# Constants of an attention and feed-forward kernel filled at other times, and the order of TensorE's attention cycle changed

## The edit

Three things change. On GpSimd the fill of the key rows' ones for the second group (`maximum_ones(1)`) goes from behind the second inverse root to a place before the first; the fill of `zeros` goes between the two roots; all other constants of `more_constants` go behind the last chunk of the front, just ahead of the copies of the values for attention. The waits of the sync engine follow: the store of `zeros` waits for 7 constants in place of 23, and a wait for all 23 stands ahead of the loads of attention's later rows. On TensorE a step of attention is ordered two units, half of the products, two units, half of the products, in place of three units, half, one unit, half.

```diff
-        BLOCKS_MADE, ALL_MADE = 5, 23
+        BLOCKS_MADE, ZEROS_MADE, ALL_MADE = 5, 7, 23
...
-            sp.wait_ge(consts, ALL_MADE)
+            sp.wait_ge(consts, ZEROS_MADE)
             sp.dma_start(shift_d.rearrange("n g j r t -> (n g j r t)").rearrange("(p f) -> p f", p=P),
                          zeros[:, :]).then_inc(shift_zeroed, 16)
...
+            sp.wait_ge(consts, ALL_MADE)
             between = [small_weights, vectors, outer_weights, biases, lambda: inner_weights(0), lambda: inner_weights(1)]
...
             def more_constants():
-                const(pool.memset(zeros[:, :], 0.0))
                 for p in range(NP):
...
             maximum_ones(0)
+            maximum_ones(1)
             chunk_root(0, 0)
+            const(pool.memset(zeros[:, :], 0.0))
+            assert made[0] == ZEROS_MADE
             chunk_root(1, 1)
-            pool.wait_ge(ln_x.rstd_ready, 2)
-            maximum_ones(1)
-            more_constants()
...
             for c in range(CHUNKS):
                 chunk(B - 1, c, True)
 
+            more_constants()
             pool.wait_ge(v_copied, U * B * CHUNKS)
...
                     scores(n, JH * m, first)
                     scores(n, JH * m + 1, first)
-                    scores(n, JH * m + 2, first)
                     if behind:
                         products(*behind, 0, first)
+                    scores(n, JH * m + 2, first)
                     scores(n, JH * m + 3, first)
                     if behind:
                         products(*behind, 1, first)
```

## The program it belongs to

```python
def attn(x):                                   # 16 heads of 16
    xd = (x @ W_down).reshape(b, t, h, s)
    keys    = einsum('bthk,hik->bthi', xd, tokeys) * s ** -0.25
    queries = einsum('bthk,hik->bthi', xd, toqueries) * s ** -0.25
    values  = einsum('bthk,hik->bthi', xd, tovalues)
    attn = softmax(einsum('bqhs,bkhs->bhqk', queries, keys))
    return einsum('bhqk,bkhs->bqhs', attn, values).reshape(b, t, e) @ W_unify + b_unify

def ffn(x):                                    # 9 paths, one chosen for each token
    xm = mix(x)                                # three neighbouring tokens, weighted
    h = einsum('bsd,pdm->bspm', xm, W1) + b1
    paths = einsum('bspm,pmd->bspd', h, W2) + b2
    idx = argmax(tanh(xm @ Wo1 + bo1) @ Wo2 + bo2)
    return layernorm(x + paths[idx]) * gamma + beta

x = x + layernorm(attn(layernorm(x)))
x = x + layernorm(ffn(layernorm(x)))
```

## Where the time went without the edit

| what | value |
|---|---|
| median of three runs | 853.99 us |
| the profiled execution: time / span | 861.34 us / 859.6 us |
| PE busy | 761.3 us (89%) |
| ACT busy | 600.6 us (70%) |
| DVE busy | 337.8 us (39%) |
| POOL busy | 103.6 us (12%) |
| exponentials, L594 | 512, 471.2 us busy, idle before them 13.8 us |
| score matmuls, L1204 | 4096, 292.8 us busy |
| product matmuls, L1220 | 2048, 268.2 us busy |
| clock granted to TensorE, mean | 0.968 |

### Its profile

One profiled execution on the slowest core, in us unless ns is written; L12 is line 12 of the kernel. 1 busy time (PEld: TensorE's weight loads), 2 busy tenths in 40 slices (PEclk: granted clock), 3 DMA queues, 4 the chain that ended last, 5 costly groups with the idle time before them and its releaser, 6 DMA issues.

```text
span 859.6 us, 18457 instructions
## 1 busy us (share of the span) xinstructions
PE 761.3 (89%) x7294; PEld 345.8 (40%) x7294; DVE 337.8 (39%) x829; ACT 600.6 (70%) x743; POOL 103.6 (12%) x122
## 2 busy tenths in 40 slices
PE   4898879989999999999999999998879978989780
PEld 2554433333333333333333333333764835656270
DVE  7997731011011011101100110112864979795864
ACT  1553479979999999999999999997044253261211
POOL 5432210000000000000000000001100113130223
PEclk9998989999999999999999999999989999999995
DMA  4476465472565366326623641500000001000011
GB/s 146 156 137 205 149 145 68 51 94 39 73 74 66 37 70 74 47 28 75 73 33 42 74 61 25 63 0 1 0 1 0 1 1 49 1 25 25 0 50 49
DMA packets 43917, 49.62 MB, mean 58 GB/s; under 512 B 9333, under 2 KB 31294, under 8 KB 43878
## 3 DMA queue, kind: packets, MB, share of 16 engines
q1 hardware_dynamic: 42742, 48.81, 33.8%
q10 hardware_dynamic: 1136, 0.31, 0.2%
HBM read 31.93 MB, written 17.17 MB: 57 GB/s over the span
## 4 chain that ended last, share of the span: by engine, by line
PE 64%; DVE 15%; ACT 9%; issue 6%; DMA 2%; SPq 1%; POOL 1%; POOLq 0%; DVEq 0%; ACTq 0%
PE psum L1204 25%; PE psum L1220 23%; ACT region L594 8%; PE psum L1337 5%; PE psum L1310 3%; DMA qk_parts<-comb 2%; DVE region L945 2%; PE psum L1260 2%; PE psum L1129 2%; PE psum L1283 1%; DVE region L1009 1%; PE psum L1141 1%; DVE comb L764 1%; POOL ln_v_rstd L443 1%; DVE ln_t_stats L706 1%
## 5 line engine op out<-in xcount | busy, mean ns | idle before, releaser
L594 ACT ACTIVATE region<-psum 128x1024 f32<-128x1024 f32 x512 | 471.2, 1214 | 13.8 <-PE psum L1204 13.8
L1204 PE MATMUL psum<-region 99*32 99x512 bf16 x4096 | 292.8, 383 | 13.4 <-ACT region L594 7.6
L1220 PE MATMUL psum<-region 128*32 128x512 f32 x2048 | 268.2, 594 | 3.0 <-issue 2.8
L1204 PEld LDWEIGHTS psum<-region 99*32 99x32 bf16 x4096 | 98.0, 95 | 265.1 <-issue 120.9
L860 DVE STREAM_TRANSPOSE region<-psum 128x512 f32<-128x512 f32 x32 | 23.0, 717 | 432.7 <-PE psum L1220 432.6
L1220 PEld LDWEIGHTS psum<-region 128*32 128x32 f32 x2048 | 63.0, 110 | 59.0 <-issue 7.8
L1310 PE MATMUL psum<-region,w 128*128 128x512 f32 x128 | 67.4, 652 | 14.6 <-DVE vall L980 14.6
L1337 PE MATMUL psum<-w,vall 128*128 128x256 f32 x320 | 71.0, 380 | 0.0
L1337 PEld LDWEIGHTS psum<-w,vall 128*128 128x128 f32 x320 | 60.6, 190 | 9.8 <-issue 1.4
L486 POOL COPY region<-vall 128x512 f32 (+1 forms) x16 | 9.8, 617 | 418.7 <-PE psum L1220 418.7
L653 ACT CAST region<-psum 128x512 bf16<-128x512 f32 x32 | 18.3, 585 | 43.0 <-PE psum L1326 43.0
(11 more groups left out here) (132 smaller groups left out, 629.0 us busy)
## 6 DMA issues: line engine op xcount, KB each, us to landing
region<-qk_parts SPq DMA_DIRECT2D x192, 128.0 KB
qk_parts<-comb SPq DMA_DIRECT2D x48, 256.0 KB, 3.1
xall<-in_L_attn_x SPq DMA_DIRECT2D x8, 512.0 KB, 3.4
out<-region SPq DMA_DIRECT2D x8, 512.0 KB, 2.9
w<-in_L_ffn_W SPq DMA_DIRECT2D x1, 512.0 KB
w<-in_L_ffn_W SPq DMA_DIRECT2D x2, 256.0 KB
shift_parts<-zeros SPq DMA_DIRECT2D x1, 384.0 KB, 2.3
region<-shift_parts SPq DMA_DIRECT2D x14, 24.0 KB
```

Of the source, the lines that this page charges most:

```text
L594: act.activation(probs[:, s % PROBS, :], bank(2 * SLOT[s], 2), ACT.Exp, scale=SCALE).then_inc(exp_done, 1)
L1204: ins = pe.matmul(bank(2 * SLOT[s] + c)[strip:strip + 32, :], krows[g][0:ROWS, j, kt * P + strip:kt * P + strip + 32], qrows[g][0:ROWS, j, ...
L1220: ins = pe.matmul(bank(6 + c)[j * 32:(j + 1) * 32, :], vst[g][:, kt, j, :], probs[:, (m * JH + j) % PROBS, c * CHUNK:(c + 1) * CHUNK], sta ...
```

## Expected

VectorE was taken to lead the front's chain of waits and ScalarE to pace attention. From 853.99 us, 2.5 us for the front and 3.2 us for attention came off, giving 848.3 us, range 844.5 to 855.0.

## On the chip

Change in run time: -0.49%.

The kernel after the change takes 852.97 us (median of 12 runs, 849.61 to 854.90), the kernel before 857.75 us (median of 12, 852.14 to 860.80). The ratio is 0.9951 with a 95% interval of 0.9927 to 0.9975: about 4.2 us faster (2.1 to 6.3). The forecast was 848.3 us from a base of 853.99 us, a ratio of 0.9933.

The account below looks back on a forecast made before the run.

Parts of the forecast that it names:

- ScalarE sets the pace: In attention: ScalarE bounds the steps, at about 0.92 us an exponential and 3.67 us a step.
- it idles at the pairs' ends: In attention: ScalarE idles only where pairs meet, 0.45 us, because the third unit's shared slot holds the products behind it.
- The size was 3.2 us: In attention: the new order closes seven gaps of 0.45 us between pairs, gaining 3.2 us.
- the steady pace would hold: Elsewhere in attention: the loop through products, unit and exponentials takes 3.57 us, just under the step's 3.67 us.
- The feared loss of 0.2 us a step: Attention's 128 steps: exposed weight loads lengthen the loop, costing 12.8 us, for 861.1 us; slower by over 0.5% had chance 0.16.
- the front, where 2.5 us were counted: In the front: moving the long fill saves 3.0 us on VectorE's chain to the first stores, counted as 2.5 us.
- 1.4 us was forecast: In the front: the moved fill of zeros stretches the first chunk's normalisation by about its own 1.41 us.
- the 4.4 us freed on the second chunk: In the front: the second normalisation, freed from the GpSimd fills, falls from 5.78 to 1.38 us.
- the danger: In the front: the moved long fill may hold up VectorE's work ahead of the statistics, losing at most 3.51 us.
- 4.4 us freed less 1.4 lost: In the front: gain on the second normalisation less the stretch of the first leaves 3.0 us, which should carry through.
- the small constants behind the front would be hidden: Behind the front: the moved small constants should be hidden ahead of attention's first products; no size given.

## Review

### Why the prediction was right on attention's mechanism and wrong on the front

The main cause of the measured gain is the new order at the last step of each of attention's eight pairs. There the third score unit takes the slot of the unit two places before it, where elsewhere it is three; in the old order the first half of the products stood behind that unit's wait, and the work that feeds the next exponentials came late. With the order changed alone the kernel ran at 0.9958 of the time before (0.9929 to 0.9986), and with it changed in that one step of 16 at 0.9957 (0.9924 to 0.9991). In the traces attention, without an unrelated pause early in its second pair, took 474.6 and 474.7 us in the two kernels with the old order and 469.4 to 469.8 us in all four that have the new order at the pair's end, about 5 us less. By the runs with the order alone the gain is 1.2 to 6.1 us, which holds these 5.

The prediction had three steps on attention.
- That ScalarE sets the pace, and that it idles at the pairs' ends, was right, as was the reason. That it idles only there was not: in the profile of the kernel before it also paused for 4.99 us early in the second pair, and this pause does not follow the order.
- The size was 3.2 us (seven times the two idle gaps of 0.18 and 0.27 us) and should have been about 5. Idle time alone does not hold the loss: a pair took 59.33 us, where 64 exponentials at 0.917 us take 58.68, so 0.65 us was lost from each pair to the next; the last pair's end adds a gap of 0.18 us and its restart. An exponential standing alone shows 1.02 us, while one in a stream costs 0.917, so each gap also costs about 0.1 us for the restart. The pitch from pair to pair has both in it.
- That the steady pace would hold, because a loop of 3.57 us fits under a step of 3.67, was right: the step after the change is still 3.67 us, and with the order alone all 512 exponentials follow each other without a gap at 0.917 us each. The feared loss of 0.2 us a step did not come.

The step that failed is the front, where 2.5 us were counted, because VectorE was taken to lead the chain of waits, so that time freed on it would carry through to the first stores. The fills acted on the two normalisations as forecast: with the long fill moved away, the second fell from 5.78 to 1.38 us, and the fill of zeros lengthened the first from 1.38 to 2.41 us (1.4 us was forecast, 1.03 came). But the first remainder, VectorE's first subtraction on the way to the stores, came at 25.95 us against 24.69: 1.26 us later, not sooner.

One reason is that the 4.4 us freed on the second chunk were mostly not on the path. TensorE was busy with the first chunk's projections until 15.46 + 5.93 = 21.39 us and waited only 0.69 us for the second normalisation. After the change it does not wait there at all, but the first chunk now reaches it 15.28 - 12.81 = 2.47 us late, and the second is transposed from 23.27 us on in place of 22.08. Its timeline in the kernel before, and then in the kernel after (transposes of the first chunk, projections, transposes of the second):

```profile
12.81 1.97 PE L1116 MATMUL psum<-ident,region 128*128 128x128 f32 x8 [3.27 <-DVE region L750]
15.46 5.93 PE L1129 MATMUL psum<-region,wdown 128*128 128x512 f32 x8 [0.68 <-ACT region L557]
22.08 1.09 PE L1116 MATMUL psum<-ident,region 128*128 128x128 f32 x8 [0.69 <-DVE region L750]
```

```profile
15.28 1.97 PE L1117 MATMUL psum<-ident,region 128*128 128x128 f32 x8 [4.04 <-DVE region L751]
17.93 5.51 PE L1130 MATMUL psum<-region,wdown 128*128 128x512 f32 x8 [0.68 <-ACT region L558]
23.27 1.04 PE L1117 MATMUL psum<-ident,region 128*128 128x128 f32 x8
```

VectorE, done early with the second chunk, then idles 3.44 us ahead of the first remainder, waiting for ScalarE's copy of what TensorE made.

The other reason is the moved fill. The prediction named the danger that it would hold VectorE's work ahead of the statistics, put it at up to 3.51 us, and then charged only 0.5 us for it. The hold came: a cast of a 128 x 128 identity, which had taken 0.16 us, took 3.07 us beside the fill. The multiplication and the statistics stood behind it, with work that they had to do anyway in part of that time, and the variance of the first chunk came 1.44 us later (11.44 against 10.00). These 1.44 us and the 1.03 us of the first normalisation are the 2.47 us by which the first chunk is late. With that cast moved behind the normalisations, the fills staying where the change put them, the multiplication took 1.30 and the statistics 1.40 us as before, and the first remainder came at 24.36 us. That is only 0.33 us sooner than in the kernel before, where 4.4 us freed less 1.4 lost would have made it 3.0: without the hold on the cast, too, the freed time did not carry through. The fill holds the cast and the normalisation, but not the multiplication, the statistics or VectorE's own fills.

The Trainium skill (page SBUF — State Buffer, section Who interferes with whom) says that copies, casts and operations with a scalar can take the pair of ports that VectorE shares with GpSimd, that the one which comes second then "fully blocks", and that an instruction with two SBUF inputs is held only by a GpSimd instruction that reads SBUF, not by one that only writes it. This case's trace agrees: 3.07 against 0.16 us for the cast, 5.78 against 1.38 us for the normalisation, and, once the cast no longer stood ahead of it, 1.30 us with or without the fill for the multiplication of two SBUF tensors.

On the total the constants gave nothing: alone, they ran at 1.0020 of the time before (0.9998 to 1.0042). In the profile after the change the late first remainder was made up on the way: the first six stores of the parts were issued over 4.58 us before and 3.47 us after, and the wait for the last to land fell from 4.48 to 3.30 us, so that the rows of the first group could start at 52.11 us instead of 53.16. Why the constants alone are then not a little faster, or whether they are slower at all, the runs do not settle. That the small constants behind the front would be hidden held: GpSimd finished them and the copies of the values at 115.9 us, before the first products at 116.8 us.

As a sum, 2.5 + 3.2 = 5.7 us were forecast and 4.2 us (2.1 to 6.3) measured: the front's 2.5 us did not come, and attention gave, by the traces, 1.8 us more than counted. That the sum came near the measured gain is luck: the two errors have opposite signs. The forecast of 848.3 us was 4.7 us under the measured median also because it started from three runs with a median of 853.99 us, where larger sets of the same kernel, 12 and 35 runs, had medians of 857.75 and 855.83.

### What to carry to other kernels

Before a GpSimd fill is moved out of the way of one VectorE instruction, look through the whole stretch it moves into for another cast, copy or operation with a scalar: even the cheapest of them can hold the queue until the fill ends, as the cast of 0.16 us did for 3.07. Before the time by which an instruction is held is counted as a gain, see how long the engine that waits for it is busy anyway: of 4.4 us here, TensorE had waited for 0.69. For a wait that comes once in a loop body, take the loss from the pitch of the body against its unhindered pace, not from the idle gaps alone. And where one profile moves by 8 us and the runs by 4, split the span by stage over several kernels with the same code in a stage, before giving any of it to the change.

### What the runs showed of the hardware that was not expected

In five of six profiles the exponentials pause early in the second pair, 78 to 80 exponentials into attention, in the first pass through the loop over pairs, for 0.27 to 4.99 us, whatever the edit; in the sixth they do not. TensorE's timeline of the kernel after has it inside a score unit, five of sixteen matmuls on, with no wait that the profile shows:

```profile
183.71 0.60 PE L1205 MATMUL psum<-region 99*32 99x512 bf16 x5
...
187.01 0.83 PE L1205 MATMUL psum<-region 99*32 99x512 bf16 x11 [2.70 <-issue]
```

It never returns in the six later passes. Its cause was not tested. At its longest it is as large as the gain of the change. The 35 runs of the kernel before spread over 11.6 us; whether the pause has a part in that, single profiles do not show. The scatter does go with the mean granted clock: the 26 runs at 0.970 or above have a median of 854.38 us, the nine below it 859.54. All twelve runs with the constants alone lay at 0.970 or above, with a median of 856.35 us, so a low clock does not hide a gain there.

The slow stretch of TensorE's clock in the front, at 75 us, appeared in two of three profiles with the old constants and in none of three with the new. TensorE's longest wait ahead of it was 4.07 and 4.08 us where it came and 3.65 us or less where it did not, which is too few profiles to call it a cause.
